# Norms and gate splits on Pool, queries inside the block inverses, two DMA queues, and 14 early projections in a gated delta rule kernel

### Which function is being tuned?

```python
x = x + 0.5 * ffn(layernorm(x))      # two structured 512x512 weights, real and imaginary half
x = x + attn(layernorm(x))
x = x + 0.5 * ffn(layernorm(x))

def attn(x):                         # 16 heads of 64, T = 2048, D = 1024
    q, k, v = (causal_dwconv4(x @ W.T) for W in (Wq, Wk, Wv))
    g, beta = log_sigmoid(x @ Wg.T), sigmoid(x @ Wb.T)
    k, q = k / norm(k), q * 64 ** -0.5
    for t in range(T):
        S = exp(g[t]) * S + beta[t] * (outer(k[t], v[t]) - outer(k[t], S @ k[t]))
        o[t] = S @ q[t]
    return o @ Wo.T
```

### What was edited?

Pool takes the bias of the third norm for all tiles and the norm itself for tiles 0 to 11 with index not 3 modulo 4. The gate splits move from VectorE to Pool. On VectorE only query 0 stands ahead of the block inverses; queries 1 to 7 and the pieces of the slab before stand between their steps. Of the block DMAs of a slab's second half ScalarE issues four of eight; of the first half's scatters SP and ScalarE each issue one parity of both kinds, where before each issued one kind. 14 in place of 12 projections stand ahead of the chain, ten in it. The gate logits stand after projection 0, and ScalarE computes the gates ahead of its convolutions 1 and 2.

```diff
-EARLY = 12
+EARLY = 14
+def gap_unit(c):
+    return 5 * (c // 2) + 2 * (c % 2)
+def update_units(c):
+    return range(gap_unit(c) + 1, gap_unit(c + 1))
...
 def gate_bank(sl, x):
-    return 4 + x if sl == 0 else (4, 1, 4, 3)[x]
+    return 4 + x if sl == 0 else (4, 0, 4, 3)[x]
...
@@ pe_inverse
-        if k < SLAB and sl + 1 < NSLAB:
+        if 4 + k < EARLY and sl + 1 < NSLAB:
             pe_projection(e, m, s, sl + 1, 4 + k)
...
-        elif k == SLAB + 3 and sl + 1 < NSLAB:
+        elif k == SLAB + 2 and sl + 1 < NSLAB:
             pe_key_norms(e, m, s, sl + 1)
@@ pe_invert
-        for n in range(3):
+        for n in range(4):
             pe_projection(e, m, s, sl + 1, n)
-        pe_gate_logits(e, m, s, sl + 1)
-        pe_projection(e, m, s, sl + 1, 3)
+            if n == 0:
+                pe_gate_logits(e, m, s, sl + 1)
@@ pe_chain
+    if nx < NSLAB:
+        e.wait_ge(s.gA, at(G_A, nx, "lnss"))
     pe_solved_values(e, m, s, SLAB * sl)
...
-            if chl == 1:
+            if chl == 0:
                 pe_gate_terms(e, m, s, nx)
-            elif chl == 3:
+            elif chl == 2:
                 pe_gate_columns(e, m, s, nx)
@@ dve_block_inverses
-        if j in (2, 5, 8, 10):
-            dve_queries(e, m, s, SLAB * sl + {2: 4, 5: 5, 8: 6, 10: 7}[j])
-        if j in (1, 4, 7, 9, 12, 13):
-            dve_behind(e, m, s, by_slab(
-                sl, {1: "F1a", 4: "F1b", 7: "F2a", 9: "F2b", 12: "F3a", 13: "F3b"}[j],
-                {1: "", 4: "W3b", 7: "", 9: "F1a", 12: "", 13: ""}[j]))
+        for q in {0: (1,), 2: (2,), 4: (3,), 6: (4,), 8: (5,), 10: (6,), 12: (7,)}.get(j, ()):
+            dve_queries(e, m, s, SLAB * sl + q)
+        dve_behind(e, m, s, by_slab(
+            sl, {1: "W3a", 3: "W3b", 5: "F1a", 7: "F1b", 9: "F2a", 11: "F2b", 13: "F3a", 14: "F3b"}.get(j, ""),
+            {5: "W3a", 9: "W3b", 13: "F1a"}.get(j, "")))
@@ dve_invert
-    for i in range(UCH):
-        dve_queries(e, m, s, SLAB * sl + i)
-        dve_behind(e, m, s, by_slab(sl, ("F0b", "", "W3a", "W3b")[i], ("F0b", "", "", "W3a")[i]))
+    dve_queries(e, m, s, SLAB * sl)
+    dve_behind(e, m, s, behind(sl, "F0b"))
     dve_block_inverses(e, m, s, sl)
...
         for n in range(4):
             dve_conv(e, m, s, sl + 1, n)
+            if n == 2:
+                dve_gate_sums(e, m, s, sl + 1)
@@ dve_inverse
-        if k <= SLAB and sl + 1 < NSLAB:
+        if 3 + k < EARLY and sl + 1 < NSLAB:
             dve_conv(e, m, s, sl + 1, 3 + k)
-            if k == 1:
-                dve_gate_sums(e, m, s, sl + 1)
@@ dve_chain
-            elif chl == 3:
-                dve_gate_splits(e, m, s, nx)
@@ act_prep
-    e.wait_ge(s.mV, done(M_V, SLAB * (sl + 1)))
+    blocks(e, m, s, sl, 1, (1,))
@@ act_invert
         for n in range(3):
             act_conv(e, m, s, sl + 1, n)
-    scatter(e, m, s, sl, 0, 1)
+            if n == 0:
+                e.wait_ge(s.sV, done(S_V, sl + 1))
+                act_gates(e, m, s, sl + 1)
+    scatter(e, m, s, sl, 0, 0, (1,))
+    scatter(e, m, s, sl, 0, 1, (1,))
     if sl + 1 < NSLAB:
-        e.wait_ge(s.sV, done(S_V, sl + 1))
-        act_gates(e, m, s, sl + 1)
         act_conv(e, m, s, sl + 1, 3)
+POOL_NORMS = [p for p in range(LAST) if p % 4 < 3]
@@ act_norm_behind
-    e.activation(co[:, 3:4], co[:, 0:1], AF.Copy, scale=-1.0).then_inc(s.lnA[2], 1)
-    e.activation(co[:, 2:3], co[:, 1:2], AF.Ln, bias=m.cst[:, 0:1]).then_inc(s.lnA[2], 1)
...
-    e.activation(co[:, 3:4], co[:, 3:4], AF.Identity, scale=co[:, 2:3]).then_inc(s.lnA[2], 1)
+    act_rstd(e, m, s, 2, i)
+    if i in POOL_NORMS:
+        return
+    e.wait_ge(s.lnP[2], i + 1)
@@ pool_slab (after edge n = 14 to 20)
+            pool_gate_split(e, m, s, sl, n - 14)
@@ pool_m_products
-        e.memset(m.xy[k][:], 0.0).then_inc(s.zP, 1)
+        e.memset(m.xy[k][:].bitcast(F32), 0.0).then_inc(s.zP, 1)
+    pool_behind(e, m, s, behind(sl, "N0 N1 N2"))
+def pool_behind(e, m, s, steps):
+    for kind, p, half in steps:
+        if kind == "N":
+            if p in POOL_NORMS:
+                pool_norm(e, m, s, 2, p)
+            else:
+                if p % 4 == 3 and p > 3:
+                    e.wait_ge(s.nrm[2], p)
+                pool_nmr(e, m, s, 2, p)
@@ pool_chain
+            splits = {1: (0, 1), 2: (2, 3), 3: (4, 5), 4: (6,)}.get(chl, ())
+            if splits:
+                e.wait_ge(s.dP, ch + 1)
+                e.wait_ge(s.cvP, 24 * nx + max(in_gap(chl) + in_update(chl)) + 1)
+            for x in splits:
+                pool_gate_split(e, m, s, nx, x)
@@ sp_m_products
-    sp_blocks(e, m, s, sl, 0)
-    sp_blocks(e, m, s, sl, 1)
+    blocks(e, m, s, sl, 0)
+    blocks(e, m, s, sl, 1, (0,))
@@ sp_invert
-    scatter(e, m, s, sl, 0, 0)
+    scatter(e, m, s, sl, 0, 0, (0,))
+    scatter(e, m, s, sl, 0, 1, (0,))
     scatter(e, m, s, sl, 1, 0)
     scatter(e, m, s, sl, 1, 1)
```

More of the change, by code:

```diff
@@ L36 @@
 ORDER = [("B", 0)] + [(_st, _s) for _s in range(NSLAB) for _st in "MPD"]
-EARLY = 12
+EARLY = 14
[3 more added lines that the diff above has]
+    return range(gap_unit(c) + 1, gap_unit(c + 1))
 def in_gap(c):
-    return EARLY + 3 * c // 2 if c % 2 == 1 else None
+    return [EARLY + u // 2 for u in (gap_unit(c),) if u % 2 == 1]
 def in_update(c):
-    return EARLY + (3 * c + 1 + c % 2) // 2
+    return [EARLY + u // 2 for u in update_units(c) if u % 2 == 1]
 BEHIND = "W0a W0b N0 W1a W1b N1 T0 W2a W2b N2 F0a F0b T1 W3a W3b N3 F1a F1b T2 F2a F2b T3 F3a F3b".split()
@@ L106 @@
 G_A = "abs relu exp ln lnss fx er cols".split()
-G_V = "sub scan lnn eh er em er2 el gh gl".split()
+G_V = "sub scan lnn".split()
+G_P = "eh er em er2 el gh gl".split()
 M_T = "x0 x1 g0 g1".split()
@@ L112 @@
 R_A = "km vt".split()
-N_A = "neg ln rstd nmr".split()
 S_V = ["zero", "diag"] + [x + str(j) for j in range(15) for x in ("m", "s")] + ["xb", "yb"]
@@ L168, in __init__ @@
         self.gV = a("gate_steps_dve")
+        self.gP = a("gate_splits_pool")
         self.erD = a("exponent_terms_in_dram")
@@ L522, in pe_key_norms @@
     if sl > 0:
-        e.wait_ge(s.iB, SLAB * sl)
+        e.wait_ge(s.iP, SLAB * sl)
     for ct in range(8):
@@ L613, in pe_prep @@
     e.wait_ge(s.mV, done(M_V, SLAB * (sl + 1)))
-    e.wait_ge(s.gV, done(G_V, sl + 1))
+    e.wait_ge(s.gP, done(G_P, sl + 1))
     for i in range(SLAB):
@@ L788, in pe_chain @@
         if nx < NSLAB:
-            pe_projection_half(e, m, s, nx, EARLY + 3 * chl // 2, chl % 2)
+            pe_projection_half(e, m, s, nx, EARLY + gap_unit(chl) // 2, gap_unit(chl) % 2)
         else:
@@ L804, in pe_chain @@
         if nx < NSLAB:
-            if chl == 1:
+            if chl == 0:
                 pe_gate_terms(e, m, s, nx)
-            elif chl == 3:
+            elif chl == 2:
                 pe_gate_columns(e, m, s, nx)
-            for u in (3 * chl + 1, 3 * chl + 2):
+            for u in update_units(chl):
                 pe_projection_half(e, m, s, nx, EARLY + u // 2, u % 2)
@@ L910, in dve_key_norms @@
     e.tensor_scalar(m.basis[96:112], m.basis[96:112], 0.5, LNN_MIN, ALU.mult, ALU.max).then_inc(s.gV, 1)
[L913 to L930, removed]
 def dve_slab(e, m, s, sl):
@@ L945, in dve_slab @@
             dve_key_norms(e, m, s, sl)
-        if n == 13:
-            dve_gate_splits(e, m, s, sl)
 def dve_m_products(e, m, s, sl):
@@ L1061, in dve_chain @@
         chl = ch % SLAB
+        if chl == 0 and nx < NSLAB:
+            dve_key_norms(e, m, s, nx)
         if ch < NCH - 1:
@@ L1067, in dve_chain @@
         if nx < NSLAB:
[L1068 to L1071, removed]
-            elif chl == 3:
-                dve_gate_splits(e, m, s, nx)
[L1074 to L1077, removed]
+            for n in in_update(chl - 1) if chl > 0 else []:
+                dve_conv(e, m, s, nx, n)
+            for n in in_gap(chl):
+                dve_conv(e, m, s, nx, n)
+            for n in in_update(chl) if chl == SLAB - 1 else []:
+                dve_conv(e, m, s, nx, n)
         else:
@@ L1288, in act_inverse @@
             e.activation(m.inv(ch, XB), m.pp[4], AF.Copy, scale=-1.0).then_inc(s.iW, 1)
-        if k < SLAB and sl + 1 < NSLAB:
+        if 4 + k < EARLY and sl + 1 < NSLAB:
             act_conv(e, m, s, sl + 1, 4 + k)
-            act_square(e, m, s, sl + 1, k)
+            if k < SLAB:
+                act_square(e, m, s, sl + 1, k)
         elif k == 1:
@@ L1295, in act_inverse @@
         act_key_norms(e, m, s, sl + 1)
+POOL_NORMS = [p for p in range(LAST) if p % 4 < 3]
 def act_norm_behind(e, m, s, i):
     co = m.lncol[0][i % 2]
-    e.wait_ge(s.lnV[2], done(LN_V, i + 1))
-    e.activation(co[:, 3:4], co[:, 0:1], AF.Copy, scale=-1.0).then_inc(s.lnA[2], 1)
-    e.activation(co[:, 2:3], co[:, 1:2], AF.Ln, bias=m.cst[:, 0:1]).then_inc(s.lnA[2], 1)
-    e.wait_ge(s.lnA[2], at(N_A, i, "ln"))
-    e.activation(co[:, 2:3], co[:, 2:3], AF.Exp, scale=-0.5).then_inc(s.lnA[2], 1)
-    e.wait_ge(s.lnA[2], at(N_A, i, "rstd"))
```

(78 more changed lines are left out.)

### What did one profiled run look like?

One profiled execution on the slowest core, in us unless ns is written; L12 is line 12 of the kernel. 1 busy time (PEld: TensorE's weight loads), 2 busy tenths in 40 slices (PEclk: granted clock), 3 DMA queues, 4 the chain that ended last, 5 costly groups with the idle time before them and its releaser, 6 DMA issues.

```text
span 862.7 us, 25058 instructions; the slowest of 8 cores (851.0 to 862.7 us)
## 1 busy us (share of the span) xinstructions
PE 694.7 (81%) x9136; PEld 352.6 (41%) x9136; DVE 567.2 (66%) x944; ACT 383.0 (44%) x757; POOL 225.9 (26%) x327
## 2 busy tenths in 40 slices
PE   3888968886869898789798888887988889457896
PEld 3344433332425554344354443443544334125552
DVE  5476735996578679758694886386948963713452
ACT  2366654433425544454464335344634353124242
POOL 2223220103344233230551141206411410180110
PEclk9999988996578899999999999798989996776899
DMA  8378889842134253222536231407262211162101
GB/s 216 119 172 224 245 239 241 166 149 80 22 41 120 64 124 99 66 43 82 62 124 235 69 116 11 112 10 115 69 234 70 66 11 20 27 100 73 51 27 73
DMA packets 139174, 90.32 MB, mean 105 GB/s; under 512 B 109972, under 2 KB 114244, under 8 KB 137894
## 3 DMA queue, kind: packets, MB, share of 16 engines
q1 hardware_dynamic: 120480, 79.44, 32.7%
q0 software_dynamic: 1680, 8.77, 7.4%
q10 hardware_dynamic: 16896, 0.53, 1.2%
HBM read 73.81 MB, written 32.05 MB: 123 GB/s over the span
## 4 chain that ended last, share of the span: by engine, by line
PE 43%; DVE 27%; issue 16%; DMA 6%; ACT 4%; POOL 1%; SPq 1%; DVEq 1%; ACTq 1%; POOLq 0%
PE ps L436 9%; DVE cacc L892 5%; PE ps L725 5%; DVE cacc L889 5%; PE ps L494 4%; PE ps L506 4%; DVE lnst L830 3%; DVE xtmp L991 2%; DMA scr_r<-R 2%; DMA xy<-scr_t 2%; PE ps L630 2%; PE ps L433 1%; PE ps L603 1%; DVE xs L995 1%; PE ps L526 1%
## 5 line engine op out<-in xcount | busy, mean ns | idle before, releaser
L494 PE MATMUL ps<-x2s,wring 128*128 128x512 bf16 x480 | 125.6, 416 | 14.0 <-DVE kq L895 10.0
L861 DVE SCALAR_TENSOR_TENSOR R<-ps,R 128x512 f32<-128x512 f32 x64 | 43.9, 687 | 71.3 <-PE ps L436 71.1
L506 PE MATMUL ps<-x2s,wring 128*128 128x512 bf16 x288 | 74.2, 394 | 11.6 <-DVE vst L895 11.3
L494 PEld LDWEIGHTS ps<-x2s,wring 128*128 128x128 bf16 x480 | 46.8, 104 | 80.5 <-issue 40.5
L892 DVE SCALAR_TENSOR_TENSOR cacc<-ps,cconvw,cacc 128x511 f32<-128x511 f32 x96 | 72.0, 750 | 10.4 <-DVE cacc L889 0.5
L889 DVE SCALAR_TENSOR_TENSOR cacc<-ps,cconvw,cacc 128x510 f32<-128x510 f32 x96 | 71.1, 740 | 11.3 <-ACT cacc L1168 10.0
L1508 POOL TENSOR_TENSOR Sm<-Sm,cols 128x512 f32<-128x512 f32 x31 | 32.8, 1058 | 161.3 <-DVE Sm L1066 160.2
L1168 ACT ACTIVATE cacc<-ps,cconvb,cconvw 128x509 f32<-128x509 f32 x96 | 74.1, 773 | 0.0
L725 PE MATMUL ps<-wring,oT 128*128 128x512 bf16 x256 | 66.6, 408 | 8.0 <-DVE vst L895 7.9
L436 PE MATMUL ps<-wR,xTt 128*128 128x512 bf16 x256 | 72.3, 409 | 0.0
L830 DVE BATCH_NORM_STATS2 lnst<-R 128x6 f32<-128x512 f32 x96 | 63.1, 685 | 9.0 <-DMA R<-x 3.7
(11 more groups left out here) (135 smaller groups left out, 1357.2 us busy)
## 6 DMA issues: line engine op xcount, KB each, us to landing
wring<-scr_w SPq DMA_DIRECT2D x120, 256.0 KB, 3.8
R<-x SPq DMA_DIRECT2D x16, 512.0 KB, 10.9
scr_r<-R SPq DMA_DIRECT2D x16, 512.0 KB, 10.7
R<-scr_r SPq DMA_DIRECT2D x16, 512.0 KB, 6.3
out<-R SPq DMA_DIRECT2D x16, 512.0 KB, 5.3
scr_x2t<-x2b SPq DMA_DIRECT2D x3, 1024.0 KB, 11.8
x2s<-scr_x2t SPq DMA_DIRECT2D x3, 1024.0 KB, 4.8
scr_w<-wk POOLq DMA_DIRECT2D x4, 512.0 KB, 9.0
```

The source lines that it names most:

```text
L494: mm = e.matmul(m.pp[tile_bank(sl, n)], slot[:, j * 128:(j + 1) * 128], m.x2s[:, j * 512:(j + 1) * 512], start=(j == 0), stop=(j == 7))
L506: mm = e.matmul(m.pp[tile_bank(sl, n)], m.wring[g % RING][:, j * 128:(j + 1) * 128], m.x2s[:, j * 512:(j + 1) * 512], start=(j == 0), stop ...
L861: e.scalar_tensor_tensor(r[:, cols], m.pp[bank], 0.5, r[:, cols], ALU.mult, ALU.add).then_inc(s.ffV[f], 1)
```

### What were the times without the change?

| what | value |
|---|---|
| median of 3 runs | 865.06 us (864.56 to 865.37) |
| profiled execution: time, span of its slowest core | 864.53 us, 862.7 us |
| busy share of PE, DVE, ACT, POOL | 81%, 66%, 44%, 26% |
| chain that ended last: PE, DVE, issue, DMA | 43%, 27%, 16%, 6% |
| mean of one convolution operation on VectorE (three to a tile) | 740 to 751 ns |
| POOL product on a 128x512 tile | 1041 to 1148 ns |
| one issue of a scatter DMA (SP, 581 to 587 us) | 0.48 to 0.63 us |
| landing of the block inverses in DRAM (581.22 us) | 2.16 us |

### What was expected?

The prediction saw the kernel alternate between a TensorE bound and a VectorE latency bound. Its terms, 20 + 12 + 3 + 6 = 41 us, were cut to about 27, giving 838 us, range 822 to 857.

### Faster or slower?

Run time went down by 5.6%.

The changed kernel takes 817.56 us (814.74 to 818.14); the kernel before, run beside it, took 865.21 us. The ratio is 0.9441, with a 95% interval of 0.9402 to 0.9481: 47.6 us faster, where the prediction gave 838 us with a range of 822 to 857. Some executions fall into a slower state, in which the cores of one die show a lower granted clock; all times, ratios and losses here are of the other runs.

The account below looks back on a forecast made before the run.

Parts of the forecast that it names:

- Splits to Pool: Gate splits leave VectorE in three chains and the first slab, Pool having room: up to 3.6 us each, 12 summed.
- Two projections from the chain to the inverse: Two tiles (4.5 us of VectorE) leave the chain for the inverse, whose tail hides part: 1 us net in three slabs.
- Block inverses behind one query instead of four: VectorE starts the block inverses earlier: 4 us from each of slabs 0, 1 and 2, 8 from the last, 20 together.
- Norms to Pool: ScalarE sheds about 1.5 us a tile ahead of the exponentials: perhaps 2 us a slab in three, 6 together.
- The discount: Two thirds of the 41 us sum kept, about 27 us, as part would reappear as TensorE work or waits.

### Why the time fell by more than the prediction said

The main cause of the fall is the work that left VectorE's queue in the serial chains. The state update of each chunk stands in one queue with the convolutions of the next slab's projections and, before, with the gate splits; in these chains what stands ahead of it delays it by its own time or more. The Trainium skill says in "PSUM — Partial Sum Buffer", section "Engine vs sequencer instructions", that the queues of ScalarE, VectorE and GpSimd are strict first-in-first-out. The traces agree: with the splits in VectorE's queue the state of the fifth chunk followed that of the fourth after 8.55 us, without them after 3.57. In the median core of the changed kernel a step with one projection tile ahead of the state takes 3.56 to 3.93 us in the second half of the chain, and a step with two takes 5.93; in the step of 3.56 VectorE works without a gap from one state to the next. The three chains fell from 50.8, 52.3 and 51.7 us to 45.4, 43.2 and 43.0, together 23.2 of the 47.6 us, and the inverses ahead of them by 4.2 more.

The prediction failed in its sizes there and in one mechanism elsewhere. What left the chains had been put at 15 us in the sum (12 for the splits, 3 for the projections) and cost 18.9 and 11.3 us when put back; the 20 us put on an earlier start of the block inverses were not found at all. Point by point:

- **Splits to Pool, forecast at up to 3.6 us for each of three chains and for the first slab.** The mechanism was right and the term too small. With the splits alone put back on VectorE in their old form the kernel took 837.07 us, a loss of 18.9, and the three chains 5.8 to 7.3 us more each. The busy time of a block of operations was taken for its price, and it was read short: the last of the seven operations shows only 0.06 us in the chain of waits and took 0.68 (the row below this list), so that the block held VectorE for 4.2 us. In the run with the splits back it held it for 4.8, one subtraction being slowed beside Pool; TensorE waited 5.0 us for the state, and its clock averaged 0.72 of full speed over 10 us that take in this wait, so that the two steps behind the block grew by about 1 us each. Pool's work is not free either: in the changed kernel VectorE waits 1.8 us in the chain of slab 1 for a decay that stands behind Pool's splits.
- **Two projections from the chain to the inverse, forecast at 1 us net in each of three slabs.** This term was mis-sized the most in proportion. With twelve projections ahead of the chain the kernel took 828.34 us, a loss of 11.3; the chains were 4.5 to 5.1 us longer, as reckoned, but the inverses were 0.5 to 0.7 us longer too, where 1 us net would have made them some 3.5 shorter. Two tiles are about 3.7 us of TensorE work at the higher clock (1.83 us for the eight matmuls of one), and they took their place in two ways: TensorE's idle time in the inverse, 4.5 to 5.1 us with twelve, fell to 2.2 to 2.9, and its mean clock, between 0.89 and 0.91 with twelve, was between 0.94 and 0.96. The forecast called the tail able to hide "part"; it hid all. Two tiles are 4.5 us on VectorE and 3.7 on TensorE, and the change relieved the chain of both at once; that VectorE's part counts rests on the lengths of the steps.
- **Block inverses behind one query instead of four, forecast at 20 us over the four slabs.** This step failed: beside the rest of the change the order of the queries was worth nothing. With the old order put back the kernel took 818.3 us, the same within the interval. The block inverses did begin about 9 us earlier in slabs 1 and 2, as forecast, but then stopped between their steps for products that TensorE had not made yet: in slab 1 the 15 steps took 23.7 us in place of 17.3. The forecast saw that TensorE has its own work ahead in the middle slabs, and still took 4 us from each; their stages became 1.1 and 1.0 us shorter. In the last slab, put at 8 us, the stage did become 7.7 us shorter, but it kept that without the new order (45.5 us in place of 45.0).
- **Norms to Pool, forecast at 6 us.** With the norm back on ScalarE the kernel took 822.58 us, a loss of 5.9, and the products' stage of slabs 1 to 3 grew by 7.0 us together. The step held within its uncertainty, which is about 5 us.
- **The discount.** A third of the sum of 41 us was taken off for work that would reappear. Only one term, the queries, came to nothing; the other three, forecast at 21 us, measured 36 when put back singly (18.9, 11.3 and 5.9). The discount put the range's lower end, 822, above the time of 817.56. Without it the forecast would have been 824 us, nearer by luck alone: the 20 us of the queries would have stood in for what the other terms lacked.

The row behind the first point, of VectorE's timeline in the kernel before (start, us, engine, line, operation):

```profile
489.43 0.68 DVE L930 TENSOR_TENSOR gam<-fx,gam 16x512 bf16<-16x512 f32 x1
```

The losses of the single runs are not shares of the 47.6 us: in the chains alone the splits and the projections lose 33.4 us (19.2 and 14.2), more than the 23.2 that the chains gained. And the preparations of the four slabs gained 12.6 us together, of which no run gave back more than 3.

Most of these 12.6 us lie in the last slab, whose preparation went from 52.7 to 45.0 us. There TensorE waits once for long, for a transposed tile that ScalarE copies only behind its eight issues of the scatter; and these begin when the block inverses are in DRAM. The wait was 12.3 to 12.9 us long before and 11.3 to 13.0 after; in the median core it ended 45.6 and 38.4 us into the stage. The first half of the scatter had landed 4.4 us before TensorE came to it, before and after, so its landing did not set this stage; and ScalarE issues eight of it in both kernels. The chain of waits, before and after (start, us, what):

```profile
751.25 2.13 DMA scr_t<-xb
...
753.51 0.37 ACTq L1680
...
757.52 0.58 ACTq L1680
...
758.25 1.03 ACT xTt L1126
...
759.53 0.58 PE ps L433
...
766.59 0.39 PE ps L654 x16
```

```profile
710.21 2.20 DMA scr_t<-xb
...
712.53 0.36 ACTq L1725
...
717.62 1.03 ACT xTt L1112
...
725.11 0.39 PE ps L664 x16
```

So what counts there is when the block inverses end: 37.4 us into the stage before, 30.9 after, 31.7 with the old order of queries and 30.5 with the norms on ScalarE. Putting back either part alone takes nothing away. The blocks came back hardly earlier (8.5 us into the stage in place of 9.1). With the old order of queries VectorE waited 5.7 us for TensorE's products ahead of the first step where the kernel before waited 10.2, and TensorE's clock over the first 6 us of the stage was 0.96 in place of 0.55; with the norms on ScalarE that clock was 0.53 again, but one query stands ahead of the steps. Either part may stand in for the other; the two were not put back together, so this cause stays open.

The clock carries a part of the gain. From the clock records, twice the length times one minus the mean granted clock, as a mean over the cores, gives the time at 1.2 GHz: in the inverses and chains of slabs 0 to 2 it was 44.7 us before and 15.3 after. How much of the 47.6 us this alone is worth was not measured, since it came with the shorter waits.

### What carries over to other kernels?

In a serial chain, look at the engine whose queue holds the carried state: here each independent operation ahead of it cost its own time, and more where TensorE then waited 5.0 us and went on at a lower clock. Move such work to stages in which the trace shows idle TensorE time, and count the idle time there before charging the move. Starting a serial computation earlier bought nothing in the middle slabs, because its steps are interleaved with products that another engine delivers at its own pace; compare the ends, not the starts. Where two parts of a change could each give the same gain, put both back together as well as singly.

### What did the hardware show that was not expected?

VectorE's first subtraction of the splits (64x512, two f32 operands in SBUF) took 1344 ns in the run with the splits back on VectorE in their old form when Pool's decay ran beside it (487.26 to 488.60 us), and 689 ns in the same run when Pool was idle. Pool lengthened too: the decay took 1.21 us where it takes 1.04 alone, the edge copy behind it 0.65 where it takes 0.19. Pool's timeline in that run (start, us, engine, line, operation):

```profile
486.84 1.21 POOL L1566 TENSOR_TENSOR Sm<-Sm,cols 128x512 f32<-128x512 f32 x1 [3.38 <-DVE Sm L1078]
488.00 0.65 POOL L1476 COPY cacc<-edges 128x3 f32<-128x3 f32 x1
495.39 1.04 POOL L1566 TENSOR_TENSOR Sm<-Sm,cols 128x512 f32<-128x512 f32 x1 [6.74 <-DVE Sm L1078]
496.37 0.19 POOL L1476 COPY cacc<-edges 128x3 f32<-128x3 f32 x1
```

The second pair, beside convolutions that read PSUM, kept its usual times. The Trainium skill, "SBUF — State Buffer", section "Who interferes with whom", says that a VectorE instruction with two SBUF inputs contends with a GpSimd instruction that reads SBUF; these rows agree. On Pool alone the same subtraction took 1.17 us and the cast 0.61, against 0.69 and 0.42 on VectorE.

The cores also drew apart: they spanned 851.0 to 862.7 us before and 789.9 to 816.6 after. The two shortest after ran at mean clocks of 0.922 and 0.931, the longest at 0.903.
